# A slot for each chunk of raw expert weights, loads skipped by condition, and all low splits on VectorE

## The chip, the cores and the metric

The kernel runs on one core of one Trainium2 chip. The metric is device time of one execution in microseconds; the median of three runs is quoted.

## The reference

The program is one layer of a perceiver over x of shape (2, 512, 512), all in float32:

```python
x = x + xattn(layernorm(x), ctx)   # per batch: gelu(x ctx^T) * (x ctx^T), times ctx; ctx is (2, 8192, 512)
x = x + attn(layernorm(x), ...)    # 8 heads of 64 with one shared key and value head, layer norms inside
x = x + ffn(layernorm(x), ...)     # 8 experts, the best two per row
# ffn, for T = 1024 rows, H = 512, F = 1024
logits = x @ router_w.T
routing_weights, selected = sparsemixer_eval(logits, 0.01)   # two experts and two weights per row
for e in range(8):
    h = silu(x @ w_gate[e].T) * (x @ w_up[e].T)
    out = out + dense_w[:, e:e + 1] * (h @ w_down[e].T)
```

Only the third part, the experts, and the routing ahead of it are touched by the change.

## The kernel before

Every matmul is done as three, to keep float32 precision: each operand is split into a high part (a copy rounded to the matmul's type, written by ScalarE, called ACT here) and a low part (the rest, a subtraction). A product is then low times high, high times low and high times high, added up in one PSUM bank (`product`, L1320).

The routing (`route`, L1127) runs on VectorE in many tiny operations. It sorts the 2 x 1024 picks by expert into blocks of 128 rows. An expert always gets at least one block; the number of blocks is fixed to `STEPS` = 8 + 15 = 23, the most that can be needed. Blocks behind the last one used count as blocks of the last expert. TensorE makes the tables from one-hot matrices: first `from_row` (which rows a block gathers) and later the rows' weights (L1558). GpSimd gathers a block's rows from DRAM with an indirect DMA (`gather`, L560).

A step s of the loop over blocks holds, on TensorE, in this order (L1612 to L1622): gate and up of the first half of the hidden columns (`gu(s, 0)`, 24 matmuls of 512 columns), the transposes of the block ahead's second half, `gu(s, 1)` (24), the transposes of this block's first half and of the next block's rows, and the down product of the block ahead (`down(s - 1)`, 24). The first product waits for `xg_lo`, the low half of the gathered and transposed rows (L1276).

An expert's weights come as six chunks of 1 MB: 0 to 3 hold gate and up, 4 and 5 hold down. A chunk goes from DRAM to a raw slot, `split_hi` (L672, ACT, L689) writes its high part, `split_lo` (L1005, VectorE, L1012) its low part. High and low parts have one place each, so `split_hi` of the next block's chunk waits until TensorE is through with this block's.

The raw slots are a ring of `RING` = 4 for all chunks in the order of their use (`number_of`, L352; the fourth slot is `wo_raw`). SP issues every load in that order (L411, L421); `load_chunk` (L398) waits until the chunk four ahead in that order has been split. Every block loads its six chunks anew, whatever its expert is; the expert's number is read into a register from `expert_reg`.

For block 0 four of the six low splits (chunks 0, 1, 4, 5; `POOL_LO`) are done by GpSimd ahead of and between its first gathers (L579, L595), the other two by VectorE (L1294, L1296), the first of them ahead of `xg_lo_step(0)`. ACT makes block 0's high splits of chunks 4 and 5 around the exponential of the routing (L816 to L819).

On VectorE a step's order is (L1298 to L1314): down splits of the block ahead, the product with silu's result (`h_step`), a low half of the transposed hidden rows, splits of the next block's chunks 0 and 1, `h_step` of the second half, another low half, `xg_lo_step(s + 1)`, and splits of the next block's chunks 2 and 3. ACT's order is alike, with `y_step` at its head: it copies a block's result from the bank DOWN_OUT, scaled, for GpSimd to scatter (L806).

Of the kernel before, what the change touches and what calls it, by code (L numbers as in the profile page):

```python
# [33 lines left out]
P = 128  # L34
# [5 lines left out]
def build(nc, x, ctxN_in, ctxT_in, Wq, Wkv, Wo, norm_w, norm_b, out_norm_w, out_norm_b, routerT, gate_upT, downT, out):  # L40
# [20 lines left out]
    CHUNKS = 6  # L61
    RING = 4
    HEAD_STEPS = 12
# [5 lines left out]
    with ExitStack() as top:  # L69
        def sem(name):  # L70
            return top.enter_context(nc.semaphore(name))
# [58 lines left out]
        row_weight = sb(top, "row_weight", [P, STEP_COLS])  # L130
        expert_at, expert_reg = sb(top, "expert_at", [P, STEPS]), sb(top, "expert_reg", [P, STEPS], I32)
        below, ones = sb(top, "below", [P, P], F32R), sb(top, "ones", [P, P], F32R)
        column = sb(top, "column", [P, P])
# [17 lines left out]
        w1.close()  # L151
        raw = [sb(top, f"raw{i}", [P, 2 * KD * 2 * P]) for i in range(RING - 1)] + [wo_raw[:].rearrange("p c d -> p (c d)")]

# [94 lines left out]

        raw_loaded = [sem(f"raw_loaded{i}") for i in range(RING)]
        x_stored, xn_stored = [sem("x_stored0"), sem("x_stored1")], sem("xn_stored")  # L250
# [6 lines left out]
        from_ready, to_ready, weight_ready, expert_ready = (sem(n) for n in ("from_ready", "to_ready", "weight_ready", "expert_ready"))  # L257
        split_hi_done, split_lo_done, first_lo_done = sem("split_hi_done"), sem("split_lo_done"), sem("first_lo_done")
        xg_loaded = [sem("xg_loaded0"), sem("xg_loaded1")]
# [13 lines left out]
        def gu_chunk(n, dst):  # L273
            c = chunk_at[n][1]
            cols = slice(2 * P * (c % 2), 2 * P * (c % 2 + 1))
            return (raw[n % RING][:].rearrange("p (u k f) -> p u k f", u=2, f=P),
                    dst[c // 2][:, :, cols].rearrange("p k (u f) -> p u k f", u=2))

        def dn_chunk(n, dst, dst_last):
            s, c = chunk_at[n]  # L280
            part = dst_last[:, KD * (c - 4):KD * (c - 3), :] if s == STEPS - 1 else dst[c - 4][:]
            return part.rearrange("p c d -> p (c d)")

        def lo_wait(engine, n):

            if n in POOL_LO:
                engine.wait_ge(first_lo_done, POOL_LO.index(n) + 1)
            else:
                engine.wait_ge(split_lo_done, n + 1 - sum(m < n for m in POOL_LO))

# [58 lines left out]

        POOL_LO = (0, 1, 4, 5)  # L350

        def number_of(s, c):  # L352

            if s == 0:
                return c
            if c < 4:
                return CHUNKS + c if s == 1 else CHUNKS * s - 2 + c
            return CHUNKS * s + 4 + c if s < STEPS - 1 else CHUNKS * s + c
# [14 lines left out]
        def _(sp):  # L373
# [23 lines left out]

            def load_chunk(n, e):  # L398
                c = chunk_at[n][1]
                if n >= RING:  # L400
                    lo_wait(sp, n - RING)
                if c < 4:
                    src = gate_up_pairs[bass.ds(4 * e + c, 1)]
                else:
                    src = down_pairs[bass.ds(2 * e + (c - 4), 1)]
                sp.dma_start(raw[n % RING][:].rearrange("p (u r) -> p u r", u=2),
                             src.rearrange("a p u r -> p (a u) r")).then_inc(raw_loaded[n % RING], 16)

            sp.wait_ge(proj_done, USES * B)
            for n in range(RING):  # L410
                if n == RING - 1:  # L411
                    sp.wait_ge(self_added, TB)
                load_chunk(n, 0)
            for t in range(NT):
# [5 lines left out]
                sp.dma_start(xn_tiles[t], xn[:, t % TB, :]).then_inc(xn_stored, 16)  # L420
            for n in range(RING, CHUNKS * STEPS):  # L421
                s, c = chunk_at[n]
                if (s, c) == (1, 0):
                    sp.wait_ge(expert_ready, 1)
                if s >= 1 and c in (0, 4):
                    e = sp.value_load(expert_reg[0:1, s:s + 1], min_val=0, max_val=E - 1)
                load_chunk(n, e if s >= 1 else 0)
            sp.wait_ge(added, 16 * STEPS)
# [7 lines left out]
        def _(pool):  # L436
# [127 lines left out]

            def split_lo(n):
                c = chunk_at[n][1]
                pool.wait_ge(split_hi_done, n + 1)
                if c < 4:
                    (src, hi), dst = gu_chunk(n, gu_hi), gu_chunk(n, gu_lo)[1]
                else:  # L570
                    src, hi, dst = raw[n % RING][:], dn_chunk(n, dn_hi, gu_hi[0]), dn_chunk(n, dn_lo, gu_lo[0])
                nc.gpsimd.tensor_tensor(dst, src, f32(hi), ALU.subtract).then_inc(first_lo_done, 1)

            pool.wait_ge(x_stored[0], 16 * (TB + 1))
            rows_of(no_row[:], xg[0], x.rearrange("b s d -> (b s) d")).then_inc(gather_tried, 16)
            for g in range(1, TB + 1):
                power("y", g)
                power("c", g)
            for n in POOL_LO[0:2]:  # L579
                split_lo(n)  # L580

            def scatter(s):
# [11 lines left out]
            gather(1)  # L594
            for n in POOL_LO[2:4]:  # L595
                split_lo(n)
            pool.wait_ge(x_stored[1], 16 * TB)
# [10 lines left out]
        def _(act):  # L608
# [63 lines left out]
            def split_hi(n):  # L672
                s, c = chunk_at[n]
                act.wait_ge(raw_loaded[n % RING], 16 * (n // RING + 1))
                if s == STEPS - 1 and c >= 4:
                    act.wait_ge(gu_done[0], STEPS)
                elif s >= 1:
                    act.wait_ge(gu_done[c // 2] if c < 4 else down_done, s)
                elif c < 2:
                    act.wait_ge(pv_done, B * HEADS)  # L680
                elif c < 4:
                    act.wait_ge(y_done, NT)
                else:
                    act.wait_ge(y_scaled, NT)
                if c < 4:
                    src, dst = gu_chunk(n, gu_hi)
                else:
                    src, dst = raw[n % RING][:], dn_chunk(n, dn_hi, gu_hi[0])
                nc.scalar.activation(dst, src, ACT.Copy).then_inc(split_hi_done, 1)  # L689
# [125 lines left out]
            xT_hi_tile("c", TB + 3, C_TURN)  # L815
            split_hi(4)  # L816
            act.wait_ge(route_gap, 1)
            nc.scalar.activation(r_exp[:], r_gap[:], ACT.Exp, scale=-1.0).then_inc(route_exp, 1)
            split_hi(5)  # L819
            xg_hi_step(0)  # L820
            for s in range(STEPS):
                last = s == STEPS - 1
                if s >= 2:
                    y_step(s - 2)
                for c in (4, 5):
                    if s >= 2:
                        split_hi(number_of(s - 1, c))
                silu_step(s, 0)
                if s >= 1:
                    hT_hi_step(s - 1, 1)  # L830
                for c in (0, 1):
                    split_hi(number_of(STEPS - 1, 4 + c) if last else number_of(s + 1, c))
                silu_step(s, 1)
                hT_hi_step(s, 0)
                if not last:
                    xg_hi_step(s + 1)
                for c in (2, 3):
                    if not last:
                        split_hi(number_of(s + 1, c))
# [6 lines left out]
        def _(dve):  # L846
# [158 lines left out]
            def split_lo(n):  # L1005
                c = chunk_at[n][1]
                dve.wait_ge(split_hi_done, n + 1)
                if c < 4:
                    (src, hi), dst = gu_chunk(n, gu_hi), gu_chunk(n, gu_lo)[1]
                else:  # L1010
                    src, hi, dst = raw[n % RING][:], dn_chunk(n, dn_hi, gu_hi[0]), dn_chunk(n, dn_lo, gu_lo[0])
                V.tensor_tensor(dst, src, f32(hi), ALU.subtract).then_inc(split_lo_done, 1)  # L1012
# [114 lines left out]
            def route():  # L1127
# [66 lines left out]
                then(V.tensor_reduce(expert_at[:], done, AX_X, ALU.add))  # L1194
                V.tensor_scalar_add(expert_reg[:], expert_at[:], -1.0).then_inc(expert_ready, 1)

                dve.wait_ge(route_exp, 1)
# [3 lines left out]
                dve.wait_ge(tabled, 1)  # L1201
                V.tensor_copy(from_row[:], TABLE[0][:, STEP_COLS:2 * STEP_COLS]).then_inc(from_ready, 1)

                then(V.reciprocal(r_mult[:], r_sum[:]))
# [87 lines left out]
            c_lo(TB - 1)  # L1292
            route()
            split_lo(2)  # L1294
            xg_lo_step(0)
            split_lo(3)  # L1296
            weigh()
            for s in range(STEPS):  # L1298
                last = s == STEPS - 1
                for c in (4, 5):  # L1300
                    if s >= 2:
                        split_lo(number_of(s - 1, c))
# [16 lines left out]
        def _(pe):  # L1319
# [253 lines left out]
            def gu(s, half):  # L1573
                lo_wait(pe, number_of(s, 2 * half + 1))
                if s >= 1:
# [19 lines left out]
            def down(s):  # L1595
                lo_wait(pe, number_of(s, CHUNKS - 1))
                pe.wait_ge(hT_lo_done[0], s + 1)
# [65 lines left out]
```

## Time and profile before

| | |
|---|---|
| median of 3 runs (lowest to highest) | 1405.32 us (1404.28 to 1412.07) |
| the profiled execution | 1401.15 us |
| its span, first to last instruction | 1399.6 us |
| mean granted TensorE clock | 0.977 |
| busy: PE, DVE, ACT, POOL | 94%, 63%, 49%, 29% of the span |
| read from HBM | 225.72 MB |
| loads of expert chunks | 69 + 35 into the first three slots, 23 + 11 into the fourth, 1 MB each |

Engines: PE is TensorE's matmuls, DVE is VectorE, ACT is ScalarE, POOL is GpSimd, SP is the engine that issues most DMAs. Busy time of PE is modelled, since matmuls are pipelined. The granted clock is TensorE's clock as a share of 2.4 GHz. "Idle before" names what an engine waited for, inferred from semaphores. Rows name the tensor that a view lies in: `xg_lo` and the low hidden halves lie in xT_lo, the gathered rows and the blocks' results in x_res.

### The profile page before, as it was taken

Reading aid. Unit: us, or ns where it says so; the run is one execution under the profiler, and the core shown is the slowest. Engines: PE = TensorE matmul, PEld = TensorE weight load, DVE = VectorE, ACT = ScalarE, POOL = GpSimd, SP = SyncE. Lnnn points to the kernel's source line nnn. Section 1 sums busy time; section 2 is a strip of 40 time slices with the busy share of each in tenths; the row PEclk is TensorE's granted clock in tenths of the full one; section 3 lists DMA queues with packets and bytes.
Section 4 is the critical chain, followed back from the end, with each engine's and each line's share of the span. In section 5 each row is a group of like instructions: output and inputs, shape, how many; then the busy total and the mean of one; then the engine's idle time right before and its main releaser. Section 6 shows DMA issues by size and latency. Waiting matters only on the chain.

```text
span 1399.6 us, 17922 instructions
## 1 busy us (share of the span) xinstructions
PE 1319.3 (94%) x6012; PEld 1081.8 (77%) x6012; DVE 880.9 (63%) x1206; ACT 687.6 (49%) x939; POOL 407.9 (29%) x320
## 2 busy tenths in 40 slices
PE   7999999999999999999999999958999998999995
PEld 5888888888878888888877777756888777877774
DVE  5544444444585444434449758867999887898883
ACT  3333333333343333333337756514887777777772
POOL 2222222222254222222215637443222221122210
PEclk9999999999999999999999999958999999999998
DMA  6232223222222232223200003236999999999994
GB/s 248 98 113 90 90 90 108 102 90 90 91 91 90 100 110 90 90 90 109 101 1 1 1 0 136 98 98 256 363 372 378 357 360 351 354 361 354 365 359 126
DMA packets 75735, 236.94 MB, mean 169 GB/s; under 512 B 6016, under 2 KB 6528, under 8 KB 75648
## 3 DMA queue, kind: packets, MB, share of 16 engines
q1 hardware_dynamic: 70448, 223.91, 43.3%
q0 software_dynamic: 5232, 12.32, 3.6%
q8 instruction: 32, 0.52, 0.2%
q14 instruction: 23, 0.19, 0.0%
HBM read 225.72 MB, written 12.58 MB: 170 GB/s over the span
## 4 chain that ended last, share of the span: by engine, by line
PE 60%; DVE 16%; DMA 14%; ACT 5%; issue 4%; SPq 0%; POOLq 0%; POOL 0%; ACTq 0%; DVEq 0%
PE bank L1324 19%; PE bank L1325 19%; PE bank L1326 18%; DMA raw<-in_gate_up 8%; DVE gu_lo L1012 5%; DMA wo_raw<-in_gate_up 4%; ACT gu_hi L689 3%; PE bank L1332 2%; DVE activated L1089 1%; DVE dn_lo L1012 1%; DMA raw<-in_down 1%; DVE probT_lo L1096 1%; ACT prob L752 1%; DVE xn L870 1%; PE bank L1456 1%
## 5 line engine op out<-in xcount | busy, mean ns | idle before, releaser
L466 POOL TENSOR_TENSOR ctxN_lo<-ctxN_raw,ctxN_hi 128x512 fp32r<-128x512 f32 x128 | 165.7, 1295 | 505.1 <-DVE ctxN_hi L920 505.1
L926 DVE TENSOR_TENSOR hid<-bank,activated 128x512 f32<-128x512 f32 x128 | 88.4, 691 | 281.3 <-ACT activated L629 281.3
L629 ACT ACTIVATE activated<-bank 128x512 f32<-128x512 f32 x128 | 76.6, 598 | 357.7 <-PE bank L1326 357.7
L1324 PE MATMUL bank<-xT_hi,ctxT_lo 128*128 128x512 f32 x512 | 201.3, 393 | 4.3 <-DVE ctxT_lo L913 4.3
L1324 PE MATMUL bank<-ctxN_hi,hidT_lo 128*128 128x512 f32 x512 | 199.5, 390 | 0.9 <-POOL ctxN_lo L466 0.9
L1326 PE MATMUL bank<-xT_hi,ctxT_hi 128*128 128x512 f32 x512 | 200.2, 391 | 0.0
L1325 PE MATMUL bank<-xT_lo,ctxT_hi 128*128 128x512 f32 x512 | 200.2, 391 | 0.0
L1325 PE MATMUL bank<-ctxN_lo,hidT_hi 128*128 128x512 f32 x512 | 199.2, 389 | 0.0
L1326 PE MATMUL bank<-ctxN_hi,hidT_hi 128*128 128x512 f32 x512 | 199.2, 389 | 0.0
L1012 DVE TENSOR_TENSOR gu_lo<-raw,gu_hi 128x2048 fp32r<-128x2048 f32 x69 | 157.2, 2288 | 29.6 <-ACT gu_hi L689 29.3
L1324 PE MATMUL bank<-gu_hi,xT_lo 128*128 128x512 f32 x376 | 153.3, 408 | 22.8 <-DVE xT_lo L1276 20.9
L689 ACT ACTIVATE gu_hi<-raw 128x2048 fp32r<-128x2048 f32 x71 | 135.8, 1919 | 49.6 <-DMA raw<-in_gate_up 47.3
L586 POOL DMA_INDIRECT acc_rows<-x_res,to_row x23 | 62.2, 2706 | 328.9 <-ACT x_res L806 328.9
L1326 PE MATMUL bank<-gu_hi,xT_hi 128*128 128x512 f32 x376 | 149.1, 397 | 0.0
L1325 PE MATMUL bank<-gu_lo,xT_hi 128*128 128x512 f32 x376 | 148.6, 395 | 0.0
L930 DVE TENSOR_TENSOR hidT_lo<-hid,hidT_hi 128x512 fp32r<-128x512 f32 x128 | 90.2, 705 | 89.5 <-ACT hidT_hi L635 89.5
L635 ACT ACTIVATE hidT_hi<-hid 128x512 fp32r<-128x512 f32 x128 | 81.1, 633 | 110.2 <-DVE hid L926 110.2
L1324 PEld LDWEIGHTS bank<-xT_hi,ctxT_lo 128*128 128x128 f32 x512 | 96.8, 189 | 26.2 <-DVE ctxT_lo L913 3.8
L1324 PEld LDWEIGHTS bank<-ctxN_hi,hidT_lo 128*128 128x128 f32 x512 | 96.1, 188 | 21.9 <-issue 1.3
L1326 PEld LDWEIGHTS bank<-xT_hi,ctxT_hi 128*128 128x128 f32 x512 | 96.7, 189 | 20.4
L1325 PEld LDWEIGHTS bank<-xT_lo,ctxT_hi 128*128 128x128 f32 x512 | 96.8, 189 | 19.8
L1326 PEld LDWEIGHTS bank<-ctxN_hi,hidT_hi 128*128 128x128 f32 x512 | 96.1, 188 | 20.0
(219 smaller groups left out, 2397.2 us busy)
## 6 DMA issues: line engine op xcount, KB each, us to landing
raw<-in_gate_up SPq DMA_DIRECT2D x69, 1024.0 KB, 8.1
raw<-in_down SPq DMA_DIRECT2D x35, 1024.0 KB, 7.4
ctxT_raw<-in_ctx_turned SPq DMA_DIRECT2D x64, 512.0 KB, 3.7
ctxN_raw<-in_ctx_rows SPq DMA_DIRECT2D x64, 512.0 KB, 4.6
wo_raw<-in_gate_up SPq DMA_DIRECT2D x23, 1024.0 KB, 8.6
wo_raw<-in_down SPq DMA_DIRECT2D x11, 1024.0 KB, 6.5
acc_rows<-x_res SPq DMA_DIRECT2D x9, 256.0 KB, 2.3
xn_rows<-xn SPq DMA_DIRECT2D x8, 256.0 KB, 2.0
```

The costliest lines, as they stand in the source:

```text
L466: nc.gpsimd.tensor_tensor(ctxN_lo[:, k % 2, :], ctxN_raw[:, (k // 2) % 2, k % 2, :], f32(ctxN_hi[:, k % 2, :]), ALU.subtract).then_inc(ctx ...
L586: nc.gpsimd.indirect_dma_start(out=acc_rows.ap(), out_offset=bass.IndirectOffsetOnAxis(ap=to_row[:, s:s + 1], axis=0), in_=y_blk[s % 2], i ...
L629: nc.scalar.activation(activated[:, k % 2, :], X1[k % 2][:, :], ACT.Gelu_apprx_tanh).then_inc(gelu_done, 1)
L635: nc.scalar.activation(hidT_hi[:, k % 2, :], hid[:, k % 2, :], ACT.Copy).then_inc(hidT_hi_done, 1)
L689: nc.scalar.activation(dst, src, ACT.Copy).then_inc(split_hi_done, 1)
L926: V.tensor_tensor(hid[:, k % 2, :], X1[k % 2][:, :], activated[:, k % 2, :], ALU.mult).then_inc(hid_done, 1)
L930: V.tensor_tensor(hidT_lo[:, k % 2, :], hid[:, k % 2, :], f32(hidT_hi[:, k % 2, :]), ALU.subtract).then_inc(hidT_lo_done, 1)
L1012: V.tensor_tensor(dst, src, f32(hi), ALU.subtract).then_inc(split_lo_done, 1)
L1324: nc.tensor.matmul(out_ap, l_lo, r_hi, start=start and i == 0, stop=False)
L1325: nc.tensor.matmul(out_ap, l_hi, r_lo, start=False, stop=False)
L1326: last = nc.tensor.matmul(out_ap, l_hi, r_hi, start=False, stop=stop and i == n - 1)
L1332: last = nc.tensor.transpose(dst[:, tile_cols(i)], src[:, tile_cols(i)], ident[:])
```

## The change

Six raw slots, one for each chunk of a block: three tensors of their own, `wo_raw`, and two places that are free by then (`xn`, and the second batch's rows of `x_res`). A load waits until the same chunk of the block ahead has been split. From block 1 on a load carries a condition, read from `expert_new`: the difference between the block's expert and that of the block ahead. If it is zero the load is skipped, and the slot's contents are used again. The splits are still done for every block.

All low splits are VectorE's. Those of block 0's chunks 0 and 1 stand in `route`, behind the copy of `from_row`; chunks 2 and 3 behind `xg_lo_step(0)`; chunks 4 and 5 of block 0, high and low, are done in step 1, as those of every other block are in the step behind.

```diff
-        raw = [sb(top, f"raw{i}", [P, 2 * KD * 2 * P]) for i in range(RING - 1)] + [wo_raw[:].rearrange("p c d -> p (c d)")]
+        raw = [sb(top, f"raw{c}", [P, 2 * KD * 2 * P])[:] for c in range(3)]
+        raw += [t.rearrange("p c d -> p (c d)") for t in (wo_raw[:], xn[:], x_res[:, TB:NT, :])]
...
-            def load_chunk(n, e):
-                c = chunk_at[n][1]
-                if n >= RING:
-                    lo_wait(sp, n - RING)
+            def load_chunk(s, c, e, new=None):
+                if s >= 1:
+                    sp.wait_ge(split_lo_done, number_of(s - 1, c) + 1)
...
+                sp.dma_start(raw[c].rearrange("p (u r) -> p u r", u=2), src.rearrange("a p u r -> p (a u) r"),
+                             cond=new).then_inc(raw_loaded[c], 16)
...
+            sp.wait_ge(xn_stored, 16 * NT)
+            sp.wait_ge(xn_turned["c"], NT)
+            load_chunk(0, 4, 0)
+            sp.wait_ge(x_stored[1], 16 * TB)
+            load_chunk(0, 5, 0)
+            sp.wait_ge(expert_ready, 2)
+            for s in range(1, STEPS + 1):
+                for t, cs in ((s, range(4)), (s - 1, range(4, CHUNKS))):
+                    if 1 <= t < STEPS:
+                        e = sp.value_load(expert_reg[0:1, t:t + 1], min_val=0, max_val=E - 1)
+                        new = sp.value_load(expert_new[0:1, t:t + 1], min_val=0, max_val=1)
+                        for c in cs:
+                            load_chunk(t, c, e, new)
...
-            for n in POOL_LO[0:2]:
-                split_lo(n)
...
-            for n in POOL_LO[2:4]:
-                split_lo(n)
...
                 for c in (4, 5):
-                    if s >= 2:
+                    if s >= 1:
                         split_hi(number_of(s - 1, c))
...
+                V.tensor_tensor(expert_new[:, 1:STEPS], expert_at[:, 1:STEPS], expert_at[:, 0:STEPS - 1],
+                                ALU.subtract).then_inc(expert_ready, 1)
...
                 V.tensor_copy(from_row[:], TABLE[0][:, STEP_COLS:2 * STEP_COLS]).then_inc(from_ready, 1)
+                split_lo(0)
+                split_lo(1)
 
                 then(V.reciprocal(r_mult[:], r_sum[:]))
...
             route()
+            xg_lo_step(0)
             split_lo(2)
-            xg_lo_step(0)
             split_lo(3)
...
-                    if s >= 2:
+                    if s >= 1:
                         split_lo(number_of(s - 1, c))
```

## Rows read from the trace of the kernel before

**Rows 1.** Stage table: stretch, length, busy PE, PEld, DVE, ACT, POOL, clock, DMA, GB/s.
```profile
965.00:985.00 20.00, 19.54 (x85) 16.10 (x86) 15.47 (x12) 12.12 (x11) 0.00 (x0) 0.91 0.80 322
1020.00:1090.00 70.00, 70.00 (x333) 58.15 (x333) 62.65 (x43) 55.56 (x47) 18.35 (x8) 1.00 1.01 375
```

**Rows 2.** Timeline of line 806: start, duration, engine, operation, idle time before.
```profile
985.00 0.69 ACT L806 ACTIVATE x_res<-bank,row_weight 128x512 f32<-128x512 f32 x1 [1.17 <-PE bank L1326]
...
1020.47 0.69 ACT L806 ACTIVATE x_res<-bank,row_weight 128x512 f32<-128x512 f32 x1 [0.53 <-PE bank L1326]
...
1377.06 0.69 ACT L806 ACTIVATE x_res<-bank,row_weight 128x512 f32<-128x512 f32 x1 [3.29 <-PE bank L1326]
```

**Rows 3.** Waits of PE, 965 to 1400: in total, times, longest.
```profile
PE bank L1324 <- DVE xT_lo L1276: 19.5, 12, 4.6
```

**Rows 4.** Chain of waits in one step: start, length, what.
```profile
1172.82 10.27 DMA raw<-in_gate_up
1183.12 1.93 ACT gu_hi L689
...
1188.55 0.60 DVE xT_lo L1276
```

**Rows 5.** Waits of ACT, 965 to 1400.
```profile
ACT gu_hi L689 <- DMA raw<-in_gate_up: 47.3, 40, 2.9
```

**Rows 6.** Waits of SP's queue, 965 to 1400.
```profile
SPq L406 <- DVE gu_lo L1012: 232.1, 86, 6.5
SPq L406 <- DVE dn_lo L1012: 75.2, 40, 2.7
```

**Rows 7.** DMA issues of the page: count, size, median from issue to landing.
```profile
raw<-in_gate_up SPq DMA_DIRECT2D x69, 1024.0 KB, 8.1
```

**Rows 8.** Timeline of DVE in one step, three instructions in a row.
```profile
1301.78 0.68 DVE L1276 TENSOR_TENSOR xT_lo<-bank,xT_hi 128x512 fp32r<-128x512 f32 x1
1302.38 2.28 DVE L1012 TENSOR_TENSOR gu_lo<-raw,gu_hi 128x2048 fp32r<-128x2048 f32 x1
1304.57 2.28 DVE L1012 TENSOR_TENSOR gu_lo<-wo_raw,gu_hi 128x2048 fp32r<-128x2048 f32 x1
```

**Rows 9.** Timeline of ACT, step 0.
```profile
959.37 1.91 ACT L689 ACTIVATE gu_hi<-wo_raw 128x2048 fp32r<-128x2048 f32 x1 [2.79 <-DMA wo_raw<-in_gate_up]
```

**Rows 10.** Timelines of DVE and POOL ahead of the routing.
```profile
908.93 0.55 DVE L870 TENSOR_SCALAR xn<-x_res,mv_c,rstd_c 128x512 f32<-128x512 f32 x1
...
912.53 4.71 DVE L870 TENSOR_SCALAR xn<-x_res,mv_c,rstd_c 128x512 f32<-128x512 f32 x1
...
912.47 9.17 POOL L572 TENSOR_TENSOR gu_lo<-raw,gu_hi 128x2048 fp32r<-128x2048 f32 x2
```

**Rows 11.** Timelines of DVE and POOL behind the routing.
```profile
939.90 2.28 DVE L1012 TENSOR_TENSOR gu_lo<-raw,gu_hi 128x2048 fp32r<-128x2048 f32 x1
...
945.49 8.75 DVE L1012 TENSOR_TENSOR gu_lo<-wo_raw,gu_hi 128x2048 fp32r<-128x2048 f32 x1
...
939.12 1.40 POOL L557 DMA_INDIRECT x_res<-xn_rows,from_row  x1 [17.48 <-issue]
940.83 2.17 POOL L557 DMA_INDIRECT x_res<-xn_rows,from_row  x1 [0.30 <-issue]
943.02 9.05 POOL L572 TENSOR_TENSOR dn_lo<-raw,dn_hi 128x2048 fp32r<-128x2048 f32 x2
```

**Rows 12.** Timelines of DVE and PE, from the copy of from_row to block 0.
```profile
937.79 0.18 DVE L1202 CAST from_row<-bank 128x24 uint32<-128x24 f32 x1 [1.62 <-PE bank L1558]
...
939.67 3.61 PE L1558 MATMUL bank<-xT_lo,xT_hi 128*128 128x48 f32 x16 [2.33 <-DVE xT_lo L1209]
...
945.62 0.79 PE L1324 MATMUL bank<-gu_hi,xT_lo 128*128 128x512 f32 x1 [1.41 <-DVE xT_lo L1276]
```

**Rows 13.** Timeline of PE, first product of step 1.
```profile
965.46 0.80 PE L1324 MATMUL bank<-gu_hi,xT_lo 128*128 128x512 f32 x1 [4.55 <-DVE xT_lo L1276]
```

**Rows 14.** Timeline of SP's queue, one load.
```profile
1300.84 0.37 SPq L406 DMA_DIRECT2D raw<-in_down  x1
```

More of the change, by code:

```diff
@@ L61, in build @@
     CHUNKS = 6
-    RING = 4
     HEAD_STEPS = 12
@@ L131, in build @@
         expert_at, expert_reg = sb(top, "expert_at", [P, STEPS]), sb(top, "expert_reg", [P, STEPS], I32)
+        expert_new = sb(top, "expert_new", [P, STEPS], I32)
         below, ones = sb(top, "below", [P, P], F32R), sb(top, "ones", [P, P], F32R)
@@ L247, in build @@
         y_begun, y_done, y_copied, self_added = sem("y_begun"), sem("y_done"), sem("y_copied"), sem("self_added")
-        raw_loaded = [sem(f"raw_loaded{i}") for i in range(RING)]
+        raw_loaded = [sem(f"raw_loaded{c}") for c in range(CHUNKS)]
         x_stored, xn_stored = [sem("x_stored0"), sem("x_stored1")], sem("xn_stored")
@@ L257, in build @@
         from_ready, to_ready, weight_ready, expert_ready = (sem(n) for n in ("from_ready", "to_ready", "weight_ready", "expert_ready"))
-        split_hi_done, split_lo_done, first_lo_done = sem("split_hi_done"), sem("split_lo_done"), sem("first_lo_done")
+        split_hi_done, split_lo_done = sem("split_hi_done"), sem("split_lo_done")
         xg_loaded = [sem("xg_loaded0"), sem("xg_loaded1")]
@@ L275, in gu_chunk @@
             cols = slice(2 * P * (c % 2), 2 * P * (c % 2 + 1))
-            return (raw[n % RING][:].rearrange("p (u k f) -> p u k f", u=2, f=P),
+            return (raw[chunk_at[n][1]].rearrange("p (u k f) -> p u k f", u=2, f=P),
                     dst[c // 2][:, :, cols].rearrange("p k (u f) -> p u k f", u=2))
@@ L282, in dn_chunk @@
             return part.rearrange("p c d -> p (c d)")
[L284 to L289, printed above, removed]
         def quarters(b):
@@ L348, in group @@
             return range(TB * g, TB * g + TB)
-        POOL_LO = (0, 1, 4, 5)
         def number_of(s, c):
-            if s == 0:
-                return c
             if c < 4:
-                return CHUNKS + c if s == 1 else CHUNKS * s - 2 + c
+                return c if s == 0 else CHUNKS * s - 2 + c
             return CHUNKS * s + 4 + c if s < STEPS - 1 else CHUNKS * s + c
@@ L405, in load_chunk @@
                     src = down_pairs[bass.ds(2 * e + (c - 4), 1)]
-                sp.dma_start(raw[n % RING][:].rearrange("p (u r) -> p u r", u=2),
-                             src.rearrange("a p u r -> p (a u) r")).then_inc(raw_loaded[n % RING], 16)
+                sp.dma_start(raw[c].rearrange("p (u r) -> p u r", u=2), src.rearrange("a p u r -> p (a u) r"),
+                             cond=new).then_inc(raw_loaded[c], 16)
             sp.wait_ge(proj_done, USES * B)
[L410 to L413, printed above, removed]
+            for c in range(3):
+                load_chunk(0, c, 0)
+            sp.wait_ge(self_added, TB)
+            load_chunk(0, 3, 0)
             for t in range(NT):
@@ L420, in _ @@
                 sp.dma_start(xn_tiles[t], xn[:, t % TB, :]).then_inc(xn_stored, 16)
[L421 to L427, printed above, removed]
+            sp.wait_ge(xn_stored, 16 * NT)
[11 more added lines that the diff above has]
+                            load_chunk(t, c, e, new)
             sp.wait_ge(added, 16 * STEPS)
@@ L563, in gather @@
                 rows_of(from_row[:, s:s + 1], xg[s % 2], xn_rows.ap()).then_inc(xg_loaded[s % 2], 16)
[L565 to L572, printed above, removed]
             pool.wait_ge(x_stored[0], 16 * (TB + 1))
@@ L673, in split_hi @@
                 s, c = chunk_at[n]
-                act.wait_ge(raw_loaded[n % RING], 16 * (n // RING + 1))
+                act.wait_ge(raw_loaded[c], 16 * (s + 1))
                 if s == STEPS - 1 and c >= 4:
@@ L680, in split_hi @@
                     act.wait_ge(pv_done, B * HEADS)
-                elif c < 4:
+                else:
                     act.wait_ge(y_done, NT)
-                else:
-                    act.wait_ge(y_scaled, NT)
                 if c < 4:
@@ L687, in split_hi @@
                 else:
-                    src, dst = raw[n % RING][:], dn_chunk(n, dn_hi, gu_hi[0])
+                    src, dst = raw[chunk_at[n][1]], dn_chunk(n, dn_hi, gu_hi[0])
                 nc.scalar.activation(dst, src, ACT.Copy).then_inc(split_hi_done, 1)
@@ L815, in _ @@
             xT_hi_tile("c", TB + 3, C_TURN)
-            split_hi(4)
             act.wait_ge(route_gap, 1)
             nc.scalar.activation(r_exp[:], r_gap[:], ACT.Exp, scale=-1.0).then_inc(route_exp, 1)
-            split_hi(5)
             xg_hi_step(0)
@@ L1010, in split_lo @@
                 else:
-                    src, hi, dst = raw[n % RING][:], dn_chunk(n, dn_hi, gu_hi[0]), dn_chunk(n, dn_lo, gu_lo[0])
+                    src, hi, dst = raw[chunk_at[n][1]], dn_chunk(n, dn_hi, gu_hi[0]), dn_chunk(n, dn_lo, gu_lo[0])
                 V.tensor_tensor(dst, src, f32(hi), ALU.subtract).then_inc(split_lo_done, 1)
@@ L1573, in gu @@
             def gu(s, half):
-                lo_wait(pe, number_of(s, 2 * half + 1))
+                pe.wait_ge(split_lo_done, number_of(s, 2 * half + 1) + 1)
                 if s >= 1:
@@ L1595, in down @@
             def down(s):
-                lo_wait(pe, number_of(s, CHUNKS - 1))
+                pe.wait_ge(split_lo_done, number_of(s, CHUNKS - 1) + 1)
                 pe.wait_ge(hT_lo_done[0], s + 1)
```

## The prediction

> **What bounds the kernel now.** I first read the stage table. In the last stage, where the 23 blocks of 128 rows go through their expert, a full stretch shows TensorE busy without a gap at granted clock 1.00 and the DMA engines full too, at 375 GB/s [rows 1]. So two limits lie close together, and the question is which ends last in a step. The steps are best timed by the activation that copies a block's result out of DOWN_OUT, since it follows the step's last matmul. Where ACT stood waiting for that matmul its start times mark TensorE's own end: 985.00, 1020.47 and 1377.06 [rows 2]. The first two are two steps apart: 17.73 us a step while TensorE has no gap. From the first to the last are 21 steps in 392.06 us, 18.67 a step. So 392.06 - 21 x 17.73 = 19.7 us of these steps are not TensorE's work at full clock.
>
> The waits of TensorE say where they are: 12 waits, 19.5 us, all on the low half of the gathered rows (xg_lo, L1276) [rows 3]. That write is small; it is late because VectorE comes to it late. The chain of waits shows the cause: a 10.27 us transfer of raw weights, the high split of that chunk on ACT, then VectorE's own order of work until it comes to xg_lo and frees TensorE [rows 4]. ACT itself stood idle 47.3 us for the transfers of gate and up weights into the first three slots alone [rows 5]. And SP stood 232.1 + 75.2 us waiting for splits to free a slot [rows 6]: with a ring of four slots for six chunks a load is only asked for when the chunk four ahead has been split.
>
> **The change, part by part.**
>
> *Loads.* Blocks are sorted by expert, every expert gets at least one block (the max with 1.0, L1166), and blocks behind the last one used carry the last expert. So of blocks 1 to 22 exactly 7 begin a new expert. 6 + 7 x 6 = 48 loads of 1 MB remain of 138; 90 are skipped. In a step without loads nothing of ACT's DMA wait is left. In the 7 others each chunk has its own slot, and it may be loaded as soon as the same chunk of the block ahead is split. Walking one step of 17.73 us through the queues (below), that is about 13 us ahead of the split that needs it, against 8.1 us median from issue to landing [rows 7] and 10.27 in the chain [rows 4]. So I put the load wait at zero in all steps.
>
> *What is late next.* VectorE's work in a step is six low splits and five small writes. In a stretch without waits one starts 2.19 us after the split ahead of it and 0.60 after a small one [rows 8]: 6 x 2.19 + 5 x 0.60 = 16.1 us, less than 17.73. ACT has six splits of 1.91 [rows 9] and five small ones under 0.7 [rows 2]: below 15. TensorE's 17.73 is the longest. I then set t = 0 where TensorE begins a step and walked the order written in the code: ACT copies the result and splits both down chunks by 4.3; silu of the first half at 5.6; the next block's first two chunks by 10.1; silu of the second half at 11.4; the last two by 16.4. VectorE, behind it, ends xg_lo at 14.7 and the last split at 19.1. TensorE wants xg_lo at 17.73 and that last split only at its second half, at 23.5. Slack is 3 us or more at each. So nothing takes the place of the wait: **-19.7 us** over 21 steps. If the slack were gone, each microsecond late would cost 21 us.
>
> *Ahead of the loop: GpSimd's splits go.* GpSimd did two of block 0's low splits in 9.17 us while VectorE normalised the last tile; that operation took 4.71 us where its twin took 0.55 [rows 10]. It is on the path: transposes, logits and routing follow it. Without GpSimd: **-4.16**.
>
> *The same two splits now stand on VectorE in the routing,* between the copy of from_row and the reciprocal. Rows of such a split run from 2.28 (GpSimd issuing gathers) to 8.75 (GpSimd in its own split) [rows 11]; GpSimd now issues only gathers, so I take the first, 2.2 start to start: **+4.4**. (At 8.75 each it would be 17.5, the whole sum 9.8 and the time about 1391.) Behind them wait the weights' table and, as TensorE runs in order, the first block's transpose. From the from_row copy to the table's matmuls took 1.88 us, from these to block 0's first product 5.95 [rows 12]; the first becomes 6.3. The gather ends well before and stays hidden. Net, block 0 begins 0.24 us later.
>
> The 2.28 us split ran beside both gathers, of 1.40 and 2.17 us, and was not stretched [rows 11]. The Trainium skill ("SBUF — State Buffer", Who interferes with whom) speaks against the edit: a VectorE instruction with two SBUF inputs and a GpSimd instruction that reads SBUF exclude each other for a whole instruction. If issuing a gather counted as such an instruction, the splits would wait for both gathers, 3.6 us, and the sum below would be 19.3 instead of 22.9 (rival A). That split's row decides against this reading; the long rows beside GpSimd's splits agree with the rule [rows 10, 11].
>
> The edits at zero: the added subtraction of 23 columns falls into VectorE's wait for the table; if not, it costs about 0.2. The other two splits of block 0 (down chunks) move into step 1, on ACT as well, where the walk gives the same slack as in any step. The splits of chunks 2 and 3 come behind xg_lo but are wanted only by the second product.
>
> *Step 0 to 1.* Here TensorE stood 4.55 us [rows 13], and its clock averaged 0.91 over the 20 us behind that [rows 1], some 1.8 us lost. ACT had waited 2.79 us for chunk 1 of block 1 [rows 9]. With the data there VectorE's split of the chunk ahead, 2.2 after a high split of 1.91, ends 0.3 after this one's high split and becomes the last: 2.79 - 0.3 = -2.5. For the clock I take half of the 1.8: -0.9. **-3.4**, from -2 to -4.5.
>
> *SP.* New waits stand ahead of block 0's down loads: for stores of xn and x that are issued before the routing. Behind them stand all later loads, the first of which a split wants only once block 0's first product, 24 matmuls, is done. Each load also reads a register more. SP's issue is 0.37 us [rows 14] and it waited over 300 us for splits in this stage [rows 6], so I cost this at zero. The trace of before shows no conditional load; bounds are 0 (below the 0.37 nothing can be gained) and, if it took over SP's whole step, 17.73 / 6 = 2.95 us each.
>
> **Sum**: 4.16 - 4.4 + 3.4 + 19.7 = 22.9 us. The tail behind the last step is not touched. The profiled execution took 1401.15, so 1378.2. The median shown is 1405.32, 4.2 above that execution, and its lowest run 3.1 above; some of this may be DMA luck that goes with the loads. I predict 1380.
>
> **The rivals.**
> A. *A gather or a clock row goes the other way in the beginning.* The splits in the routing wait for both gathers, 3.6 us, and step 1 keeps its slow clock: 22.9 - 4.5 = 18.4 gained, about 1384. For it: VectorE's rows beside GpSimd's splits [rows 10]. Against: the unstretched split [rows 11].
> B. *A new wait of TensorE remains.* VectorE has only 1.6 us less work than TensorE in a step, and its order is fixed; a wait of 0.5 us a step gives back 10.5: about 1390. For it: VectorE is the last link in every wait now. Against: two steps in a row ran at 17.73 even beside full DMA engines [rows 2].
> C. *The loads are not really skipped,* or a skipped load still takes its time. Then a step moves the 6 MB as before, at a rate that is already at its full share, and 18.7 a step stays; only the beginning gains: about 1400, no change.
> D. *Slower: SP becomes the bound.* Six conditional loads and four register reads stand in order on one queue. It decides from 2.95 us a load. At 3.5 a step takes 21.0: + 2.3 x 21 = 49, about 1450. For it: no row prices a conditional load. Against: 0.37 an issue, and hundreds of idle microseconds on SP.
>
> **How the numbers follow.** Forecast 0.66, A 0.10, B 0.13, C 0.06, D 0.05. About 0.5%, 7 us, is what a measurement of this kernel can tell from no change. Forecast, A and B are faster by more than that: 0.89. C is the same: 0.06. D is slower: 0.05. The range runs from 1369 (1.8 us of clock and 4 us of run-to-run luck beyond the sum) to 1396, between B and C; beyond it lie C, D and a little of each tail, under 0.2.
>
> **What would show it.** DMA share of a stage stretch falling to about a third, some 90 MB less moved, ACT's waits for transfers gone, TensorE's waits on xg_lo gone after step 1, ACT's result copies 17.7 us apart all through, and the last normalisation at 0.55 us. The gap from the from_row copy to the table's matmuls should read 6.3. Wrong would be: result copies still over 18.2 us apart, the splits in the routing over 3 us each, or SP without idle time.

## The result, and the profile after

The changed kernel takes 1398.64 us (median of 10 runs, 1395.99 to 1401.70), the kernel before 1410.59 beside it (10 runs, 1404.28 to 1414.46): ratio 0.992, 95% interval 0.990 to 0.994. It is faster, by 12 us where about 25 were forecast, and its time lies 2.6 us above the forecast range. The profiled execution took 1395.99 with a span of 1394.1, against 1401.15 and 1399.6.

Everything that the prediction wanted to see gone is gone. The stage table of the changed kernel (columns as in [rows 1]) has TensorE busy without a gap, at full clock, beside DMA engines that are half idle (their share over the steps is 0.46, from 985 to 1371, where about a third was forecast):

```profile
1020.00:1090.00 70.00, 70.00 (x327) 56.90 (x326) 63.42 (x43) 54.85 (x48) 17.63 (x8) 1.00 0.59 190
1160.00:1230.00 70.00, 70.00 (x325) 56.86 (x325) 63.35 (x44) 55.43 (x48) 15.29 (x8) 1.00 0.51 159
```

In [rows 1] the same 70 us held 333 matmul records where 327 and 325 stand here: busy without a gap, and yet slower. (A few records can be missing from a trace, so the count alone proves nothing.) The waits of TensorE from 965 on, against [rows 3], and all of ACT's, against [rows 5], which has no DMA in it any more:

```profile
PE bank L1305 <- DVE xT_lo L1257: 2.3, 1, 2.3
PE bank L1305 <- DVE xT_lo L1253: 1.8, 1, 1.8
```

```profile
ACT activated L765 <- PE bank L1307: 60.4, 45, 1.9
ACT x_res L785 <- PE bank L1307: 39.3, 23, 6.9
```

The copies of a block's result, which answer to [rows 2]: each waited for the matmul, so each marks TensorE's own end.

```profile
990.85 0.69 ACT L785 ACTIVATE x_res<-bank,row_weight 128x512 f32<-128x512 f32 x1 [1.30 <-PE bank L1307]
1008.98 0.69 ACT L785 ACTIVATE x_res<-bank,row_weight 128x512 f32<-128x512 f32 x1 [1.31 <-PE bank L1307]
1027.12 0.69 ACT L785 ACTIVATE x_res<-bank,row_weight 128x512 f32<-128x512 f32 x1 [1.30 <-PE bank L1307]
...
1371.33 0.69 ACT L785 ACTIVATE x_res<-bank,row_weight 128x512 f32<-128x512 f32 x1 [4.96 <-PE bank L1307]
```

They are 18.13 us apart, step after step (380.48 us for 21), not 17.73. With no wait left in a step, the step itself got 0.4 us longer. And the last stage began 8.6 us later than before, behind stages that the change does not touch. The landmark for this is the first row statistics of the self attention's result for the second batch (stats_y on VectorE, called the first row statistics below): they stand at 903.50, in the kernel before at 894.89.

The beginning, VectorE and then TensorE and GpSimd (answering to [rows 10 to 13]):

```profile
921.15 0.55 DVE L847 TENSOR_SCALAR xn<-x_res,mv_c,rstd_c 128x512 f32<-128x512 f32 x1
...
942.47 0.18 DVE L1181 CAST from_row<-bank 128x24 uint32<-128x24 f32 x1 [1.17 <-PE bank L1539]
942.57 4.48 DVE L989 TENSOR_TENSOR gu_lo<-raw,gu_hi 128x2048 fp32r<-128x2048 f32 x2
```

```profile
948.75 3.61 PE L1539 MATMUL bank<-xT_lo,xT_hi 128*128 128x48 f32 x16 [6.39 <-DVE xT_lo L1190]
954.72 0.80 PE L1305 MATMUL bank<-gu_hi,xT_lo 128*128 128x512 f32 x1 [1.41 <-DVE xT_lo L1257]
...
970.90 0.50 PE L1305 MATMUL bank<-gu_hi,xT_lo 128*128 128x512 f32 x1 [2.35 <-DVE xT_lo L1257]
```

```profile
943.47 2.29 POOL L552 DMA_INDIRECT x_res<-xn_rows,from_row  x1 [22.36 <-DVE from_row L1181]
946.07 1.81 POOL L552 DMA_INDIRECT x_res<-xn_rows,from_row  x1 [0.30 <-issue]
```

SP's queue in one step shows what a skipped load costs: 0.07 us, where an issued one takes 0.37 ([rows 14]).

```profile
1101.38 0.37 SPq L395 DMA_DIRECT2D wo_raw<-in_gate_up  x1
...
1119.83 0.07 SPq L395 DMA_DIRECT2D wo_raw<-in_gate_up  x1
```

Where the time went, from landmarks of the profiled executions (us). The two last columns are kernels of the next section: "aligned" is the changed kernel with its tensors moved back to their old places, "late splits" is that kernel with two splits put later.

| stretch | before | after | forecast change | measured | aligned | late splits |
|---|---|---|---|---|---|---|
| start to stats_y | 894.89 | 903.50 | 0 | +8.61 | 893.06 | 894.65 |
| stats_y to block 0's first product | 50.73 | 51.22 | +0.24 | +0.49 | 51.20 | 46.80 |
| to the first result copy | 39.38 | 36.13 | -3.4 | -3.25 | 35.73 | 35.07 |
| 21 steps | 392.06 | 380.48 | -19.7 | -11.58 | 371.16 | 371.96 |
| to the end of the span | 22.5 | 22.8 | 0 | +0.2 | 22.8 | 22.3 |

So two rows of five are off, by 8.6 and 8.1 us, and both are matmul time. Which matmuls these are, the groups by line and shape tell (busy us, mean ns of one, idle us before). First the kernel before, two groups of the cross attention and one of the experts, then the same groups of the changed kernel:

```profile
L1326 PE MATMUL bank<-xT_hi,ctxT_hi 128*128 128x512 f32 x512 | 200.2, 391 | 0.0
L1326 PE MATMUL bank<-ctxN_hi,hidT_hi 128*128 128x512 f32 x512 | 199.2, 389 | 0.0
L1325 PE MATMUL bank<-dn_lo,xT_hi 128*128 128x512 f32 x176 | 68.5, 389 | 0.0
```

```profile
L1307 PE MATMUL bank<-xT_hi,ctxT_hi 128*128 128x512 f32 x512 | 203.5, 397 | 0.0
L1307 PE MATMUL bank<-ctxN_hi,hidT_hi 128*128 128x512 f32 x512 | 199.7, 390 | 0.0
L1306 PE MATMUL bank<-dn_lo,xT_hi 128*128 128x512 f32 x176 | 70.2, 399 | 0.0
```

### The profile page after: what moved, and what is told of

Read it like the earlier page. It is cut to its first block, busy times and chain, and to the rows that moved or that the text cites. A ratio compares the mean times of both kernels' runs of the same rounds, so it can differ in the third digit from the quotient of the medians.

```text
span 1394.1 us, 18056 instructions
## 1 busy us (share of the span) xinstructions
PE 1330.1 (95%) x6012; PEld 1078.3 (77%) x6012; DVE 878.7 (63%) x1211; ACT 683.0 (49%) x939; POOL 389.0 (28%) x316
## 2 busy tenths in 40 slices
DMA packets 51256, 142.57 MB, mean 102 GB/s; under 512 B 4576, under 2 KB 5088, under 8 KB 51168
## 4 chain that ended last, share of the span: by engine, by line
PE 86%; DVE 8%; ACT 2%; issue 2%; DMA 1%; POOLq 0%; SPq 0%; POOL 0%; ACTq 0%; DVEq 0%
PE bank L1305 27%; PE bank L1306 27%; PE bank L1307 27%; PE bank L1313 4%; DVE activated L1066 1%; DVE probT_lo L1073 1%; ACT prob L731 1%; DVE gu_lo L989 1%; PE bank L1437 1%; DVE stats_b L828 1%; DVE q_o L1006 1%; PE bank L1539 1%; ACT probT_hi L725 0%; PE bank L1438 0%; DMA acc_rows<-x_res,to_row 0%
## 5 line engine op out<-in xcount | busy, mean ns | idle before, releaser
L1307 PE MATMUL bank<-xT_hi,ctxT_hi 128*128 128x512 f32 x512 | 203.5, 397 | 0.0
L569 POOL DMA_INDIRECT acc_rows<-x_res,to_row x23 | 43.3, 1882 | 315.5 <-ACT x_res L785 315.5
L668 ACT ACTIVATE gu_hi<-raw 128x2048 fp32r<-128x2048 f32 x69 | 129.9, 1920 | 0.0
L1306 PEld LDWEIGHTS bank<-ctxN_lo,hidT_hi 128*128 128x128 f32 x512 | 96.1, 188 | 21.6
```

What stands on the lines that cost most here:

```text
L569: nc.gpsimd.indirect_dma_start(out=acc_rows.ap(), out_offset=bass.IndirectOffsetOnAxis(ap=to_row[:, s:s + 1], axis=0), in_=y_blk[s % 2], i ...
L1306: nc.tensor.matmul(out_ap, l_hi, r_lo, start=False, stop=False)
L1307: last = nc.tensor.matmul(out_ap, l_hi, r_hi, start=False, stop=stop and i == n - 1)
```

## The experiments

The first question was whether the place is the cause (theory: 92 bytes shift one operand of these products against the other, and this costs about 17 us) or a rate that differs between executions, or between programs for another reason (rivals).

**The kernel before, once more.**

> The kernel before, unchanged, for its trace on the same chip as the runs beside it. Theory ADDRESS (the added 92-byte tensor moves every tensor allocated behind it by 96 bytes, so that a matmul's stationary operand and its moving operand no longer lie at the same offset, and such matmuls start 0.233 us apart instead of 0.227): three matmuls take 0.68 us everywhere, in the cross attention and in the expert steps. Theory CHIP (the two traces came from chips or executions with a different matmul rate): on one chip all kernels have the same rate, 0.68 or 0.70, whichever it is.

1414.42 us. The first row statistics stood at 895.85, and the matmuls took what they took before (xT_hi with ctxT_hi 390 ns). Its steps were uneven and took 404.28 us for 21, not 392.06; here are three of its copies and TensorE's longest group of waits:

```profile
1021.80 0.67 ACT L806 ACTIVATE x_res<-bank,row_weight 128x512 f32<-128x512 f32 x1
1040.99 0.67 ACT L806 ACTIVATE x_res<-bank,row_weight 128x512 f32<-128x512 f32 x1
1060.76 0.70 ACT L806 ACTIVATE x_res<-bank,row_weight 128x512 f32<-128x512 f32 x1
```

```profile
PE bank L1324 <- DVE xT_lo L1276: 28.5, 15, 4.5
```

So the matmul rate repeats, and the spread of the kernel before lies mostly in the load waits of its steps: the execution on which the prediction was built was a quick one, with 19.5 us of these waits where this one has 28.5.

**The changed kernel, with the pad made smaller by what `expert_new` takes.**

```diff
-        to_next_256 = sb(top, "to_next_256", [P, 80])
+        to_next_256 = sb(top, "to_next_256", [P, 56])
```

> The changed kernel with the padding tensor to_next_256 made 96 bytes smaller, so that all tensors behind it lie where they lay in the kernel before. ADDRESS: three matmuls in 0.68 us in every product, expert steps 17.73 us apart instead of 18.12, the last stage begins some 8.6 us sooner; 8.6 + 21 x 0.39 = 16.8 us less than the changed kernel, about 1380 where that takes 1398. CHIP: the same as the changed kernel, about 1398, with the rate of the kernel before on this chip.

1376.73 us (6 runs, 1374.91 to 1378.98), ratio 0.977 (0.974 to 0.980). Nothing but addresses differs from the changed kernel, and 22 us came back by the medians, more than the 16.8 expected; between the two profiled spans it is 20.2, of which 10.4 lie ahead of the first row statistics and 9.3 in the steps. Groups, then copies of this kernel:

```profile
L1307 PE MATMUL bank<-xT_hi,ctxT_hi 128*128 128x512 f32 x512 | 199.9, 390 | 0.0
L1306 PE MATMUL bank<-dn_lo,xT_hi 128*128 128x512 f32 x176 | 68.6, 390 | 0.0
```

```profile
1015.38 0.69 ACT L785 ACTIVATE x_res<-bank,row_weight 128x512 f32<-128x512 f32 x1 [1.15 <-PE bank L1307]
1033.07 0.69 ACT L785 ACTIVATE x_res<-bank,row_weight 128x512 f32<-128x512 f32 x1 [1.15 <-PE bank L1307]
```

A step takes 17.69 us, and the first row statistics stand at 893.06. Against this kernel all six groups of the experts' matmuls were slower in the changed one, by 3 to 9 ns a matmul.

**The kernel before, with 92 unused bytes in the place of `expert_new`.**

```diff
+        shift_96 = sb(top, "shift_96", [P, STEPS], I32)
```

> The kernel before with an unused tensor of 92 bytes where the changed one has expert_new; nothing else is different. ADDRESS: products of gathered rows with weights, and the first products of the cross attention, at 0.70 us for three; the cross attention's second products, whose two operands are both moved, stay at 0.68. The last stage begins 8.6 us later; its steps were at 18.67 by their loads and come to 18.7 to 19. Together 9 to 15 us slower than before. CHIP: no difference from before.

1418.99 us (5 runs), ratio 1.0075 (1.0042 to 1.0107): a tensor that nobody touches makes the kernel slower. The first row statistics came at 903.66, as in the changed kernel. Its 21 steps took 397.0 us, between the 392.06 and 404.28 of the two executions above: it waited less in them, 12.3 us against 14.9 and 24.0, and needed more outside the waits, 384.7 us against 377.1 and 380.3. So part of what the slower matmuls cost there filled time that was spent in waits. One of its groups:

```profile
L1327 PE MATMUL bank<-xT_hi,ctxT_hi 128*128 128x512 f32 x512 | 203.5, 397 | 0.0
```

**The changed kernel, with `expert_new` allocated ahead of x_res**, so that xT moves by the same 96 bytes as the rest.

```diff
+        expert_new = sb(top, "expert_new", [P, STEPS], I32)
...
-        expert_new = sb(top, "expert_new", [P, STEPS], I32)
```

> The changed kernel with expert_new allocated ahead of x_res, so that both operands of every product are moved by 96 bytes. If the offset between the two operands matters: 0.68 us for three everywhere, about 1380 like the realigned kernel. If each operand's own distance from a 256-byte boundary matters: 0.70 us in every product, the second products of the cross attention too, 1398 to 1405. CHIP: the same as the changed kernel.

1376.75 us (4 runs), ratio 0.977 (0.973 to 0.980). xT, too, now lies 96 bytes behind its old place, and the group is back at its old duration:

```profile
L1307 PE MATMUL bank<-xT_hi,ctxT_hi 128*128 128x512 f32 x512 | 199.7, 390 | 0.0
```

So it does not count where a tensor lies by itself; what counts is how the tensors ahead of the pad lie to those behind it. That it is the two operands of one product is inferred from which groups slowed down, and it is not all of it: ctxN_lo and hidT_hi both lie behind the pad, and their products took 389 ns in the kernels with equal offsets, 391 at 96 bytes and 392 at 32.

**Other shifts**, by the pad's length (72, 88 and 64 columns).

```diff
-        to_next_256 = sb(top, "to_next_256", [P, 80])
+        to_next_256 = sb(top, "to_next_256", [P, 72])
```

> The changed kernel with the tensors behind the padding moved by 64 bytes against the gathered rows, instead of 96. Three matmuls of an expert step at 0.70 us if any offset of the two operands costs; 0.68 if only offsets that are no multiple of 64 do. About 1397 or 1377.

> The same with 128 bytes. 0.70 us for three and about 1397 if any offset below 256 costs; 0.68 and about 1377 if a multiple of 64 or 128 is enough.

> The changed kernel with a pad of 64 columns instead of 80: activated and what lies behind it move by 32 bytes instead of 96. Shifts of 0, 64, 96 and 128 bytes gave steps of 17.69, 17.83, 18.06 to 18.12 and 18.06 us. If the cost grows with the shift, 32 bytes give 17.7 to 17.83 a step and a time between 1377 and 1391. Rival, that any shift that is not a multiple of 64 costs the whole 0.4: about 18.1 a step and 1396 to 1399.

One run each, beside those at 0 and 96:

| shift in bytes | first row statistics, us | 21 steps, us | a step | execution, us |
|---|---|---|---|---|
| 0 | 893.06 | 371.16 | 17.67 | 1376.84 |
| 32 | 907.12 | 379.72 | 18.08 | 1398.71 |
| 64 | 905.24 | 373.92 | 17.81 | 1390.77 |
| 96 | 903.50 | 380.48 | 18.12 | 1395.99 |
| 128 | 906.23 | 378.85 | 18.04 | 1395.75 |

The cost does not grow with the shift. Every shift tried costs, 64 the least in the steps but not in the stages ahead of them. Only equal offsets were free. The spread between executions is smaller than the cost: in the seven traces with equal offsets the first row statistics stand between 892.1 and 895.9, in the five with a shift between 903.5 and 907.1. No simple rule came out of it.

The second question was which part of the change frees the steps: rival C said that a step that still moves its 6 MB would take 18.7 us.

**The pad mended and all 138 loads issued.**

```diff
-                sp.dma_start(raw[c].rearrange("p (u r) -> p u r", u=2), src.rearrange("a p u r -> p (a u) r"),
-                             cond=new).then_inc(raw_loaded[c], 16)
+                sp.dma_start(raw[c].rearrange("p (u r) -> p u r", u=2), src.rearrange("a p u r -> p (a u) r")).then_inc(raw_loaded[c], 16)
```

> The realigned changed kernel with the condition taken off the loads: six slots stay, all 138 loads are done. If the skipped bytes are what frees the steps: a step moves 6 MB as before at the same full DMA engines, steps come 18.7 to 19.1 us apart as before, 21 x 1.0 to 1.4 = 21 to 29 us more than the realigned kernel, about 1398 to 1406. If the slots are what frees them (a load is asked for some 13 us ahead instead of when the chunk four ahead is split): steps stay under 18.0 and the time under 1385.

1378.80 us (4 runs, 1378.55 to 1378.98), ratio 0.980 (0.977 to 0.984). The steps run at 17.69 with every load made. Stage table, and ACT's waits for loads from 965 on:

```profile
1020.00:1090.00 70.00, 70.00 (x333) 58.33 (x332) 65.15 (x45) 56.62 (x48) 16.85 (x9) 1.00 1.03 386
1160.00:1230.00 70.00, 70.00 (x335) 58.30 (x334) 65.14 (x45) 55.95 (x49) 16.97 (x8) 1.00 1.02 386
```

```profile
ACT gu_hi L667 <- DMA xn<-in_down: 3.8, 1, 3.8
ACT gu_hi L667 <- DMA x_res<-in_down: 2.1, 1, 2.1
```

The DMA engines moved 386 GB/s over 70 us, against 375 and 338 in the two executions of the kernel before in the same stretch, and 370 over the steps as a whole against 354: the rate that seemed full was not. With six slots a load is asked for as soon as the same chunk of the block ahead is split, and that is early enough. What skipping adds lies at the end, where the last block's down chunks come late (those two waits): from the 22nd result copy to the end of the span 26.6 us instead of 22.8. The medians differ by 2.1, less than those of the kernel before taken beside them (1406.30 and 1410.45).

**The kernel before with the condition alone**, ring of four and GpSimd's splits kept, pad mended. It leaves out the right weights: in a ring of four a skipped load leaves another chunk in its slot, so only its time counts.

```diff
-                             src.rearrange("a p u r -> p (a u) r")).then_inc(raw_loaded[n % RING], 16)
+                             src.rearrange("a p u r -> p (a u) r"), cond=new).then_inc(raw_loaded[n % RING], 16)
```

> The kernel before with its ring of four slots and its splits on GpSimd, but with the condition on every load from block 1 on. A skipped load leaves another chunk in its slot, so the later blocks' products are of wrong weights; the time is what is read. expert_new is allocated with 56 columns left of to_next_256, so that nothing moves. The kernel with six slots and no skipping ran its steps at 17.69 us. Theory 1, either of the two parts alone frees the steps: with 90 of 138 loads gone the rest land soon enough from the ring as well, the steps take 17.7 to 17.8 us, and the time is some 25 to 32 us under the kernel before, about 1376 to 1384. Rival, it is how early a load is asked that counts: the seven blocks with a new expert still wait as every block of the kernel before does, 1.5 us or more each, some 10 us more: about 1388 to 1394. In both the last step's loads, of an old expert, are gone, and the normalisation beside GpSimd's splits stays at 4.71.

1376.38 us (4 runs, 1373.57 to 1377.91), ratio 0.973 (0.966 to 0.980). Its waits of ACT for loads, and of TensorE, from 965 on:

```profile
ACT gu_hi L691 <- DMA wo_raw<-in_gate_up: 9.4, 6, 3.8
ACT gu_hi L691 <- DMA raw<-in_gate_up: 7.3, 9, 2.1
```

```profile
PE bank L1328 <- DVE xT_lo L1276: 1.8, 1, 1.8
PE bank L1328 <- DVE xT_lo L1280: 0.6, 1, 0.6
```

Some blocks' splits still wait for weights, 16.7 us in all, but next to nothing of it reaches TensorE (0.6 us; the wait of 1.8 us comes behind these 21 steps, as it does in the kernel before): 21 steps take 372.0 us. So either part alone frees the steps, by the time read here.

The third question was the price of the two splits in the routing.

**The pad mended, and `split_lo(0)` and `split_lo(1)` put behind the write of to_row.**

```diff
                 V.tensor_copy(from_row[:], TABLE[0][:, STEP_COLS:2 * STEP_COLS]).then_inc(from_ready, 1)
-                split_lo(0)
-                split_lo(1)
...
                 V.tensor_tensor(to_row[:], TABLE[0][:, STEP_COLS:2 * STEP_COLS], pad_row[:], ALU.subtract).then_inc(to_ready, 1)
+                split_lo(0)
+                split_lo(1)
```

> The realigned changed kernel with the two splits in the routing moved behind the last write of the routing (to_row), where VectorE waits 4.9 us for TensorE and ACT until xg_lo. If they cost the path their 4.4 us, as the prediction has it: table matmuls 1.9 us behind the from_row copy instead of 6.3, the first product 4.4 us sooner, about 1372. If the gather is what block 0 waits for: less than that, down to nothing.

1371.82 us (5 runs, 1369.80 to 1374.01), ratio 0.975 (0.973 to 0.978). It is the fastest version here, 27 us under the changed kernel by the medians. Its table and first product on TensorE:

```profile
935.49 3.61 PE L1539 MATMUL bank<-xT_lo,xT_hi 128*128 128x48 f32 x16 [1.98 <-DVE xT_lo L1188]
941.45 0.79 PE L1305 MATMUL bank<-gu_hi,xT_lo 128*128 128x512 f32 x1 [1.41 <-DVE xT_lo L1257]
```

TensorE waited 1.98 us for the table's operand instead of 6.39, and from stats_y to the first product 46.80 us instead of 51.20: the 4.4 us that the two splits were priced at. They now run while the weights' table is made.

## Why the prediction was wrong

The forecast was 1380, the time 1398.64. By its own steps:

- **The step that failed: "TensorE's 17.73 is the longest"**, with the -19.7 us made of it. 17.73 was read from [rows 2] as what a step's matmuls take, a constant of the kernel. It is a constant only while xT and the weights keep their places. The change moved the weights, and a step takes 18.12: 21 x 0.39 = 8.2 us given back.
- **"The edits at zero"** priced the subtraction into `expert_new` by its time (0.17 us, hidden, as forecast) and not the tensor by its place. That cost the other 8.6 us, in stages that the sum did not hold at all, since nothing in them is edited. 1378.2 + 8.2 + 8.6 = 1395.0; the profiled execution took 1395.99. The pad's name, to_next_256, stood in the code ahead of the tensors concerned; the prediction did not ask what it was for. The prediction's own sign of being wrong, copies over 18.2 us apart, was set too wide to catch this: they came at 18.13.
- **"12 waits, 19.5 us" as where the 19.7 us are: misread, without harm to the sum.** The longest of the twelve, 4.6 us, ends at 965.46 [rows 13], ahead of the first landmark at 985.00, and is the wait of "Step 0 to 1". Within the 21 steps TensorE waited 14.9 us in 11 waits; that the two totals agree was chance. The other 4.8 us were slower work of TensorE, which no run explains. They went as well: with the pad mended the 21 steps take 371.16 us, 20.9 less than in the kernel before.
- **No wait in the place of the one removed: right.** TensorE waits twice in the stage, 4.1 us; with the pad mended the steps are 17.67 to 17.69 us. Rival B did not happen.
- **What frees the steps: half wrong, without harm to the sum.** The prediction gave it to the skipped loads, and its rival C held that without skipping 18.7 a step would stay. With six slots and no skipping the steps take 17.69, and with skipping and the old ring 17.7: C's price was wrong. It took 375 GB/s for a full rate, and 386 were held. The Trainium skill ("HBM Reference", Specifications (TRN2)) gives a core that streams alone about 425 GB/s, well above its share when both cores of a pair do; the trace agrees in that 375 was no ceiling, and how near 425 this kernel could come no run here shows.
- **-4.16 and +4.4: right.** The normalisation took 0.55 us, the table came 6.28 us behind from_row (6.3 forecast). Two splits took 4.48 us while GpSimd issued gathers of 2.29 and 1.81: not stretched, so the first half of rival A did not happen. By the rule of the Trainium skill ("SBUF — State Buffer", Who interferes with whom) on a VectorE instruction with two SBUF inputs beside a GpSimd instruction that reads SBUF, read so that issuing a gather counts as one, it would have been some 8 (an estimate, 4.4 + 3.6); this row decides against that reading, as [rows 11] did. The 0.55 in the place of 4.71 shows that GpSimd's own splits stretched the normalisation, but that operation reads one tensor and two columns: of the prediction's two groups it is [rows 11], with 8.75, that agrees with the rule for two inputs.
- **Step 0 to 1, -3.4: the number right (-3.25; -3.65 with the pad mended), in part by luck.** TensorE's stand there is 2.35 us, from 4.55 [rows 13]: -2.2, near the -2.5 forecast. The -0.9 for the clock did not come where it was put: over the 20 us behind the stand the granted clock is 0.91 again, so the second half of rival A, step 1 keeping its slow clock, did happen. In its place block 0 took 1.46 us less from its first product to that stand (13.83 from 15.29), at a granted clock of 0.88 where it had been 0.81 in the kernel before; step 1, with slower matmuls, took 0.41 more.
- **SP at zero: right.** A skipped load is a row of 0.07 us, and SP still waits 204.0 + 89.5 us for splits. Rival D did not happen. 94 MB less were moved (236.94 to 142.57), 90 forecast.

With the pad mended the sum held: 1378.2 forecast for the profiled execution, 1376.84 measured. The gain is then larger than forecast, 33.7 us by medians side by side (1410.45 to 1376.73) against 22.9, since the kernel before mostly takes longer than in the execution that the sum was made from (1401.15).

What stays open: why a matmul is slower when its operands lie at different offsets, which of the two matters and whether another tensor takes part, and by what rule the cost goes with the shift. The runs show that the cost is there, and that equal offsets avoid it.

## What to carry to other kernels

A new tensor, however small, moves all that is allocated behind it; compare the addresses of the matmul operands before and after a change, and look in the profile for stages that changed without being edited. An engine that shows no gap is not at its best rate for that: compare the mean duration of the same instruction in both traces. When a sum of waits is matched with a stretch of time, count only the waits inside that stretch. Where a ring asks for loads late, more slots or fewer loads can both be enough; try each alone before building both.

## What the runs showed of the hardware that was not expected

- A 128 x 128 by 128 x 512 matmul of xT with ctxT, its two operands at equal offsets, took 390 to 393 ns in the records of the cross attention (three groups of 512), at offsets 96 bytes apart 396 to 397. An expert step, with 72 such matmuls, took 17.7 and 18.1 us. Shifts of 32, 64 and 128 bytes cost as well. Moving both operands by 96 bytes cost nothing.
- The DMA engines of the core moved 386 GB/s over 70 us, beside TensorE busy throughout and VectorE busy for 65.15 us of them, with six slots of 1 MB; with the ring of four slots 338 to 375.
- A load skipped by its condition left a row of 0.07 us on SP, and its semaphore still told that it was done: every block's high splits wait on it, and they went on.
